# A recurrent scan by blocks on three engines: the order of its loop rewritten, and eleven products that nobody reads

## The chip, the cores and the metric

One Trainium2 chip, one launch on its eight cores. Each core computes one eighth of the output by itself; nothing is exchanged between cores. The metric is the device time of the slowest core, in microseconds. TensorE is PE in the rows, VectorE is DVE, ScalarE is ACT, GpSimd is POOL, SyncE (which issues the loads) is SP.

## What is computed

The reference, cut to what matters here:

```python
def step(h, xs):                     # a GRU over T = 1024 positions, 256 wide
    z = sigmoid(x_z + h @ U_z + v_z)
    r = sigmoid(x_r + h @ U_r + v_r)
    hh = tanh(x_h + r * h @ U + v_h)
    return (1 - z) * h + z * hh
logits = h @ gate_w.T                # 14 experts, the best 2 of each token
hh = gelu(einsum('nd,edf->nef', h, w1) + b1)
out = einsum('nef,efd->ned', hh, w2) + b2
x = x + clip(h + w0 * out[top0] + w1 * out[top1], -100, 100)
x = x + bitlinear_ffn(modulated(x))  # weights and activations rounded to few bits
```

A core owns 256 output tokens of one of the two sequences and runs all 1024 positions of the recurrence.

## The kernel before

The recurrence is not stepped. It is solved in passes: with the gates computed from the states of the pass before, a state is `keep * h + taken`, one scan along the positions, so each pass is a set of products, a set of activations and one scan. The 1024 positions are four blocks (0 to 3) of 256. The width of 256 is two halves of 128 partitions, so a product of one gate for one block is four matmuls of 128x256 (`products`, L344), with a high and a low 16-bit part of each operand where precision is wanted.

**Stages.** The kernel first makes the 16-bit parts and runs a first pass without products of states (n = 0 to 3), then three rough passes in 16 bit (n = 4 to 15). Then a loop is entered, whose body is run once where the result has settled, as in these runs. Its body runs three exact passes, E, D and F, over the four blocks. E is computed in full: `project` (x times W, three parts of four matmuls) and `exact` (eight matmuls). D and F only add the product of what the states moved by: `add` (four matmuls), and `undo` takes the D part back with the negated weights `u_neg`. After the loop come logits, the softmax and choice of two experts on VectorE, then 14 experts, which TensorE fills wholly, and a last feed-forward net.

**One block of one pass** goes round three engines. VectorE's `update` (L1138 or L1142) and `update_change` (L1153) give the product r*h or what it moved by; `change` (L1207) gives what h moved by; TensorE multiplies (L344); ScalarE applies tanh to each gate from PSUM (`gate_r`, `gate_z`, `gate_u`, two activations each, L764) and makes `keep` (L785); VectorE makes `taken` (`take`, L1161), copies the first column from the block before (`edge32`, L1180; for block 0 a memset and a multiplication by `real` that zeroes three columns, L1182 and L1185), and scans (`scan`, L1194). Block b of a pass needs the end of block b-1; pass D of a block needs pass E of it.

**Order.** Nothing is scheduled at run time. The order of each engine's work in the loop is a list written out by hand, and the tables SUMS, READ, TURNS, UPDATES, CHANGES and ENDS give the semaphore value that belongs to each step. A step whose wait is not yet met holds everything listed behind it on its engine. Four blocks can't all be in flight: a gate's sum for one block is a tenant of one of eight PSUM banks (TENANTS), and blocks 2 and 3 take over banks of blocks 0 and 1.

**Beside this**, ScalarE and VectorE split the weights of the first two experts in the loop (`early_split`, L790, and `early_low`, L1222); `low_x(b)` (L969) makes the low part of block b's input; GpSimd makes `u_neg` (L315); `moved(b)` (L425 and L426 on TensorE, L1212 on VectorE) and `moved_first` (L1217) measure how far the states moved, `flag_sums`, `flag_products` and `verdict` make of it a number that the last small product (L561) spreads, and `next_pass` (L1251) and `next_limit` make of that the loop's limit for each engine. At the end of the body TensorE projects two gates of block 0 for a next turn, which in these runs isn't wanted. `hT_hi`, `hT_lo` and `hT_all` are the states that the experts read.

## Time and profile before

| | |
|---|---|
| median of 3 runs | 232.06 us (230.85 to 243.76) |
| profiled execution, its own time | 232.31 us |
| span of the slowest core in it (core 0) | 230.8 us |
| spans of the other cores | 226.1 to 228.9 us |
| busy share of core 0: PE, DVE, ACT, POOL | 81%, 79%, 70%, 6% |
| mean granted TensorE clock of core 0 | 0.932 |

The first 56 us are loads, the first pass and the rough passes; the loop takes until some 126 us, the experts until some 205 us, the rest is the last net. A row of a timeline gives start, duration, engine, line, operation, what it writes and reads, how many instructions are merged in it, and in brackets how long the engine had been idle before it and what released it. The granted clock is 1.00 at the upper of TensorE's two levels (2.4 GHz) and 0.50 at the lower (1.2 GHz).

### The profile page before, as it was taken

Reading aid. Unit: us, or ns where it says so; the run is one execution under the profiler, and the core shown is the slowest. Engines: PE = TensorE matmul, PEld = TensorE weight load, DVE = VectorE, ACT = ScalarE, POOL = GpSimd, SP = SyncE. Lnnn points to the kernel's source line nnn. Section 1 sums busy time; section 2 is a strip of 40 time slices with the busy share of each in tenths; the row PEclk is TensorE's granted clock in tenths of the full one; section 3 lists DMA queues with packets and bytes.
Section 4 is the critical chain, followed back from the end, with each engine's and each line's share of the span. In section 5 each row is a group of like instructions: output and inputs, shape, how many; then the busy total and the mean of one; then the engine's idle time right before and its main releaser. Section 6 shows DMA issues by size and latency. Waiting matters only on the chain.

```text
span 230.8 us, 4633 instructions; the slowest of 8 cores (226.1 to 230.8 us)
## 1 busy us (share of the span) xinstructions
PE 186.2 (81%) x1411; PEld 145.3 (63%) x1412; DVE 183.3 (79%) x345; ACT 161.8 (70%) x300; POOL 13.4 (6%) x27
## 2 busy tenths in 40 slices
PE   0186979998959679866769969899999999995644
PEld 0064746665848558642556958688888888883322
DVE  0369679999997887988786475898999999967592
ACT  2348678887926857589275687678989978967551
POOL 7000000000430000000001204000000000000000
PEclk9999999999979979995695999999999999999985
DMA  4999980000029300000000799534620000000001
GB/s 121 272 291 355 311 295 30 3 1 0 3 80 327 141 4 0 3 0 0 0 1 3 243 291 365 175 111 145 216 104 0 0 3 3 1 1 0 3 0 45
DMA packets 4515, 22.77 MB, mean 99 GB/s; under 512 B 894, under 2 KB 1292, under 8 KB 2316
## 3 DMA queue, kind: packets, MB, share of 16 engines
q1 hardware_dynamic: 4348, 22.47, 29.6%
q8 instruction: 12, 0.20, 0.3%
q14 instruction: 11, 0.09, 0.2%
q10 hardware_dynamic: 144, 0.01, 0.0%
HBM read 22.21 MB, written 0.26 MB: 97 GB/s over the span
## 4 chain that ended last, share of the span: by engine, by line
PE 56%; DVE 17%; issue 11%; ACT 9%; DMA 4%; DVEq 1%; ACTq 0%; SPq 0%
PE bank L344 23%; PE bank L601 14%; PE bank L588 13%; DMA head<-in_first 4%; PE bank L339 3%; ACT room L764 2%; DVE room L1194 2%; ACT room L884 1%; DVE room L1496 1%; DVE pre_room L1142 1%; DVE pre_room L1207 1%; DVE pre_room L1153 1%; DVE room L1161 1%; DVE w_split_sb L1373 1%; DVE room L1435 1%
## 5 line engine op out<-in xcount | busy, mean ns | idle before, releaser
L344 PE MATMUL bank<-parts 128*128 128x256 f16 x216 | 34.7, 323 | 11.4 <-ACT parts L711 9.1
L764 ACT ACTIVATE room<-bank,vb_act 128x256 f32<-128x256 f32 x72 | 29.5, 471 | 20.1 <-PE bank L344 19.7
L601 PE MATMUL bank<-w_split_sb,room 128*128 128x256 f16 x312 | 36.2, 272 | 2.5 <-DVE room L1369 1.8
L344 PEld LDWEIGHTS bank<-parts 128*128 128x128 f16 x216 | 24.4, 116 | 18.4 <-issue 12.6
L601 PEld LDWEIGHTS bank<-w_split_sb,room 128*128 128x128 f16 x312 | 30.2, 98 | 6.7 <-issue 3.1
L588 PE MATMUL bank<-hT_hi,w_split_sb 128*128 128x256 f16 x224 | 33.7, 273 | 0.3 <-ACT room L889 0.3
L344 PE MATMUL bank<-pre_room,parts 128*128 128x256 f16 x144 | 23.1, 292 | 10.2 <-DVE pre_room L1207 6.2
L884 ACT ACTIVATE room<-bank,b_sb 128x256 f32<-128x256 f32 x56 | 23.2, 465 | 7.7 <-PE bank L588 6.3
L344 PEld LDWEIGHTS bank<-pre_room,parts 128*128 128x128 f16 x144 | 14.2, 103 | 16.8 <-issue 13.2
L588 PEld LDWEIGHTS bank<-hT_hi,w_split_sb 128*128 128x128 f16 x224 | 22.0, 99 | 3.0 <-issue 0.5
L344 PE MATMUL bank<-state,parts 128*128 128x256 f16 x160 | 22.8, 272 | 0.0
L588 PE MATMUL bank<-hT_lo,w_split_sb 128*128 128x256 f16 x112 | 21.4, 273 | 0.0
L1369 DVE TENSOR_TENSOR room<-room 128x1024 f16<-128x1024 f32 x13 | 15.9, 1222 | 6.2 <-ACT room L889 6.0
L1038 DVE TENSOR_TENSOR_SCAN state<-keep,taken 128x515 f16<-128x515 f16 x16 | 19.6, 1226 | 0.1
L1373 DVE SCALAR_TENSOR_TENSOR w_split_sb<-main,w_split_sb 128x1024 f16<-128x1024 f32 x16 | 19.2, 1219 | 0.4 <-ACT w_split_sb L874 0.2
L344 PEld LDWEIGHTS bank<-state,parts 128*128 128x128 f16 x160 | 15.6, 98 | 4.4
L889 ACT ACTIVATE room<-room 128x512 f16<-128x512 f32 x26 | 16.4, 630 | 2.4
L874 ACT ACTIVATE w_split_sb<-main 128x1024 f16<-128x1024 f32 x16 | 16.3, 1040 | 0.0
L1194 DVE TENSOR_TENSOR_SCAN room<-room 128x515 f32<-128x515 f32 x12 | 14.7, 1228 | 1.5 <-DVE room L1161 0.7
L1435 DVE SCALAR_TENSOR_TENSOR room<-bank,room 128x256 f32<-128x256 f32 x28 | 12.2, 476 | 2.3 <-PE bank L601 2.1
L588 PEld LDWEIGHTS bank<-hT_lo,w_split_sb 128*128 128x128 f16 x112 | 11.0, 98 | 1.3
L1161 DVE SCALAR_TENSOR_TENSOR room<-room 128x512 f32<-128x512 f32 x12 | 8.3, 688 | 2.8 <-ACT room L764 2.4
(195 smaller groups left out, 292.2 us busy)
## 6 DMA issues: line engine op xcount, KB each, us to landing
main<-in_w SPq DMA_DIRECT2D x10, 1024.0 KB, 12.1
head<-in_w SPq DMA_DIRECT2D x4, 1024.0 KB, 8.0
head<-in_first SPq DMA_DIRECT2D x2, 768.0 KB, 10.2
head<-in_first SPq DMA_DIRECT2D x2, 512.0 KB, 9.4
pre_room<-in_wgT SPq DMA_DIRECT2D x1, 1024.0 KB, 13.3
pre_room<-in_wuT SPq DMA_DIRECT2D x1, 1024.0 KB, 15.5
pre_room<-in_wdT SPq DMA_DIRECT2D x1, 1024.0 KB, 16.1
head<-in_uw SPq DMA_DIRECT2D x1, 768.0 KB, 13.6
```

Of the source, the lines that this page charges most:

```text
L344: last = mm(half_of(bank, m), weights[:, gt, k, m * P:(m + 1) * P], values[:, k], start=(first and k + m == 0), stop=True, skip_group_chec ...
L588: last = mm(p_up[e % 2][half][:, f % 2 * TOK:(f % 2 + 1) * TOK], w1_part(e, part)[:, k, f * P:(f + 1) * P], states[:, k], start=(i + k == ...
L601: last = mm(p_dn(e, t), values[:, e % 2, f, t * P:(t + 1) * P], w2_part(e, part)[:, f], start=(i + f == 0), stop=(i == 2 and f == KF - 1), ...
L764: last = A(values[:, SCANS[f"{p}{b}"] % 4, m], half_of(held(gt, b), m), ACT.Tanh, bias=vb_act[:, gt * KD + m:gt * KD + m + 1], scale=0.5 / ...
L874: A(w_part(e, which, 0), w_raw(e, which), ACT.Copy, scale=W_SCALE).then_inc(s["hi_made"], 1)
L884: A(hid[:, f], p_up[e % 2][half][:, f % 2 * TOK:(f % 2 + 1) * TOK], ACT.Gelu, bias=b1_sb[:, e, f:f + 1], scale=1.0 / PRE_SCALE).then_inc(s ...
L889: A(hid_hi[:, e % 2, 2 * half:2 * half + 2], hid[:, 2 * half:2 * half + 2], ACT.Copy).then_inc(s["hid32_made"], 1)
L1038: V.tensor_tensor_scan(flat(state16[:, n % NBL])[:, 0:SPAN], flat(keep16[:, n % 3])[:, 0:SPAN], flat(taken16[:, n % 2])[:, 0:SPAN], 0.0, A ...
L1194: scan_ = V.tensor_tensor_scan(flat(state32[:, b])[:, 0:SPAN], flat(keep[:, n % 4])[:, 0:SPAN], flat(taken[:, n % 3])[:, 0:SPAN], 0.0, ALU ...
L1369: V.tensor_tensor(hid_lo[:, e % 2], hid, hid_hi[:, e % 2], ALU.subtract).then_inc(s["hid_made"], 1)
L1373: V.scalar_tensor_tensor(out=w_part(e, which, 1), in0=w_raw(e, which), scalar=W_SCALE, in1=w_part(e, which, 0), op0=ALU.mult, op1=ALU.subt ...
L1435: V.scalar_tensor_tensor(out=acc[:, t], in0=p_dn(e, t), scalar=(gate_dn if e < NE - 1 else gate)[:, t, e:e + 1], in1=acc[:, t], op0=ALU.mu ...
```

## The change

The same three passes over the same blocks, with these edits:

- TensorE: the order of the steps in the loop is another; inputs of blocks are projected in parts between other steps; gates Z and U of block 0 are projected ahead of the loop, after n = 1 and n = 2, where before Z and R were, both after n = 2; at the end of the body the two projections for a next turn stand ahead of the last small product. `unread(6)` and `unread(5)` issue eleven matmuls of 128x512 into a bank that nobody reads then, the six ahead of `add("D", U_, 3)`, the five after `moved(0)`.
- `no_take` (two matmuls of 128x3) adds a large number to the first three columns of block 0's Z sums, which takes the place of the multiplication by `real`.
- `u_neg` is made by ScalarE ahead of the loop.
- VectorE: another order; `low_x(1)` stands at n = 5 and `low_x(3)` in the loop; two of the four `early_low` stand after the loop as `low_after`; `moved_first` reads a quarter of the columns; the states that the experts read are made in smaller pieces.
- ScalarE: another order to match, states of block 2 copied by itself.
- SP: the three weights of the last net are loaded before those of experts 8 and 9, and these two only once two experts' hidden values are there. The head buffer is laid out differently, with the same sizes.

```diff
@@ gpsimd
-            pool.wait_ge(s["u_lo_made"], 3)
-            g.tensor_scalar(u_neg[:], u_hi[:], -1.0, None, ALU.mult).then_inc(s["u_neg_made"], 1)
@@ scalar, ahead of the loop
+            A(u_neg[:], uw, ACT.Copy, scale=-W_SCALE).then_inc(s["u_neg_made"], 1)
@@ tensor, new functions
+            def no_take():
+                for m in range(KD):
+                    mm(half_of(held(Z_, 0), m)[:, 0:EDGE], ident_pad[:], pad16[:], start=False, stop=True, skip_group_check=True)
+            def unread(count):
+                pe.wait_ge(s["last_taken"], ENDS["F1"])
+                for _ in range(count):
+                    mm(p_flag[:], wx_hi[:, Z_, 0, 0:P], x_hi[:, 0], start=True, stop=True, skip_group_check=True)
@@ tensor, first pass
-                if n == NBL - 2:
-                    pe.wait_ge(s["w_lo_made"], 3)
+                if n == 1:
+                    pe.wait_ge(s["w_lo_made"], 1)
                     project(Z_, 0)
-                    project(R_, 0)
+                if n == 2:
+                    pe.wait_ge(s["w_lo_made"], 2)
+                    project(U_, 0)
@@ sync
             sp.wait_ge(s["loop_done"], 1)
-            for e in (SLOTS, SLOTS + 1):
-                sp.dma_start(raw(e), a["w12"][e]).then_inc(ld_e[e], 16)
             sp.dma_start(l1_raw[:, 0], a["wgT"]).then_inc(s["ld_wg"], 16)
             sp.dma_start(l1_raw[:, 1], a["wuT"]).then_inc(s["ld_wu"], 16)
             sp.dma_start(l1_raw[:, 2], a["wdT"]).then_inc(s["ld_wd"], 16)
+            sp.wait_ge(s["hid_made"], 2)
+            for e in (SLOTS, SLOTS + 1):
+                sp.dma_start(raw(e), a["w12"][e]).then_inc(ld_e[e], 16)
@@ vector, edge32 of block 0
-                    V.memset(taken[:, n % 3, :, 0:1], 0.0)
-                    take_made(p, b)
-                    counted(V.tensor_tensor(taken[:, n % 3, :, 1:RES], taken[:, n % 3, :, 1:RES],
-                                            real[:].unsqueeze(1).broadcast_to([P, KD, EDGE]), ALU.mult), f"edge {p}{b}")
+                    counted(V.memset(taken[:, n % 3, :, 0:1], 0.0), f"edge {p}{b}")
@@ vector, after the loop
+            low_after(1)
             dve.wait_ge(s["logits_made"], 1)
...
             V.tensor_tensor(dl[:], lg[:], row(0), ALU.subtract).then_inc(s["ex_asked"], 1)
+            low_after(3)
             dve.wait_ge(s["ex_made"], 1)
```

The lists of the loop's body after the change, TensorE's first (waits left out but for those that the prediction speaks of), then VectorE's, from the diff:

```
TensorE: project(Z1, parts 0 1) project(R1) project(R0, 0) project(U1, 0) project(R0, 1 2) exact(R0)
  exact(R1) exact(Z0) project(R2, 0) project(Z2, 0) exact(U0) project(U1, 1 2) project(R2, 1)
  project(Z1, 2) exact(Z1) exact(U1) project(Z2, 1) add(D,R0) project(R2, 2) exact(R2)
  project(Z2, 2) add(D,Z0) exact(Z2) add(D,U0) add(D,R1) add(D,Z1) undo(R0) add(F,R0) undo(U0)
  add(D,U1) undo(R1) undo(Z0) add(F,Z0) wait q_s F0, project(U2, 0) add(F,U0) project(U2, 1 2)
  exact(U2) wait last_taken F0, project(Z3, 0) project(R3, 0) add(F,R1) project(R3, 1 2)
  project(Z3, 1 2) exact(R3) wait d_h_s D2, project(U3, 0) add(D,R2) exact(Z3) project(U3, 1 2)
  exact(U3) add(D,Z2) undo(Z1) undo(U1) add(F,Z1) add(F,U1) add(D,U2) add(D,R3) add(D,Z3)
  undo(R2) unread(6) add(D,U3) moved(0) unread(5) add(F,R2) undo(R3) undo(U2) undo(Z2) moved(1)
  add(F,Z2) add(F,R3) undo(U3) moved(2) add(F,U2) undo(Z3) add(F,Z3) moved(3) add(F,U3)
  two flag sums, logits(0) project(Z0) no_take project(U0), last small product
VectorE: update E0, edge E0, update E1, low_x(3), take E0, scan E0, change D0, edge E1, early_low(0),
  update D0, take E1, update_change D0, scan E1, edge D0, change D1, take D0, update E2, scan D0,
  update D1, change F0, edge D1, update_change D1, early_low(2), update F0, update_change F0,
  take D1, scan D1, take F0, edge E2, edge F0, change F1, take E2, scan E2, update F1, change D2,
  scan F0, edge F1, update E3, update D2, update_change D2, update_change F1, take E3, edge E3,
  scan E3, change D3, take F1, take D2, scan F1, update D3, edge F2, edge D2, update_change D3,
  scan D2, moved_first, edge D3, change F2, take D3, moved(0), scan D3, change F3, update F2,
  moved(1), update_change F2, update F3, moved(2), update_change F3, take F2, moved(3),
  worst_change, scan F2, flag_sums, take F3, flag_products, edge F3, verdict, scan F3
```

Before, the steps on the way to the last blocks stood as `take F1, scan F1, update D3, update_change D3, moved_first, take D2, edge D2, moved(0), take D3, scan D2, ... change F2, scan D3`, and TensorE's end as `... add(F,U3) logits(0)`, the last small product, `project(R0) project(Z0)`. ScalarE's list is rearranged to the same order of blocks, and its copy of the early states (L846, L847) stands ahead of `gate_u D3`.

## Rows read from the trace of the kernel before

**Rows 1.** Windows of core 0: stretch, its us, busy PE, PEld, DVE, ACT, POOL, granted clock.

```profile
104.00:122.00 18.00, 12.45 (x72) 8.21 (x73) 15.03 (x30) 11.37 (x25) 0.00 (x0) 0.69 0.00 0
...
152.00:205.00 53.00, 52.84 (x484) 46.97 (x482) 49.52 (x60) 46.51 (x78) 0.00 (x0) 1.00 0.18 61
```

**Rows 2.** Timeline, first steps: start us, us, engine, line, operation.

```profile
21.48 1.53 ACT L737 ACTIVATE parts<-head 128x1536 f16<-128x1536 f32 x1
21.65 7.05 PE L344 MATMUL bank<-parts 128*128 128x256 f16 x46
...
27.92 0.84 ACT L717 ACTIVATE keep<-bank,vb_keep 128x256 f16<-128x256 f32 x2 [2.20 <-PE bank L344]
...
34.04 0.43 DVE L1030 TENSOR_TENSOR taken<-room 128x512 f16<-128x512 f16 x1 [1.09 <-ACT room L745]
```

**Rows 3.** Timeline, entry of the loop.

```profile
56.54 1.47 PE L344 MATMUL bank<-parts 128*128 128x256 f16 x12 [0.47 <-PEq L484]
...
60.90 4.29 DVE L969 SCALAR_TENSOR_TENSOR parts<-head,parts 128x512 f16<-128x512 f32 x2
...
61.14 4.39 POOL L315 TENSOR_SCALAR pre_room<-parts 128x1536 f16<-128x1536 f16 x1 [55.42 <-DVE parts L991]
...
65.12 0.68 DVE L1138 SCALAR_TENSOR_TENSOR rh_kept<-room,state 128x512 f16<-128x512 f32 x1
...
65.94 1.62 PE L344 MATMUL bank<-rh_kept,parts 128*128 128x256 f16 x8 [2.68 <-DVE rh_kept L1138]
```

**Rows 4.** Timeline, one hop over the three engines.

```profile
69.74 1.23 DVE L1194 TENSOR_TENSOR_SCAN room<-room 128x515 f32<-128x515 f32 x1 [0.17 <-DVE room L1185]
...
76.23 0.69 DVE L1153 SCALAR_TENSOR_TENSOR pre_room<-pre_room,rh_kept 128x512 f16<-128x512 f32 x1
...
77.07 1.20 PE L344 MATMUL bank<-pre_room,parts 128*128 128x256 f16 x8 [0.99 <-DVE pre_room L1153]
...
77.77 0.84 ACT L764 ACTIVATE room<-bank,vb_act 128x256 f32<-128x256 f32 x2 [0.75 <-PE bank L344]
...
78.71 0.69 DVE L1161 SCALAR_TENSOR_TENSOR room<-room 128x512 f32<-128x512 f32 x1
```

**Rows 5.** Timeline, blocks 1 and 3 to blocks 2 and 3.

```profile
99.88 1.23 DVE L1194 TENSOR_TENSOR_SCAN room<-room 128x515 f32<-128x515 f32 x1 [0.16 <-DVE room L1180]
...
101.21 0.69 DVE L1207 SCALAR_TENSOR_TENSOR pre_room<-room,state 128x512 f16<-128x512 f32 x1
101.82 0.68 DVE L1161 SCALAR_TENSOR_TENSOR room<-room 128x512 f32<-128x512 f32 x1
...
102.75 1.23 DVE L1194 TENSOR_TENSOR_SCAN room<-room 128x515 f32<-128x515 f32 x1 [0.24 <-DVE room L1161]
...
103.89 0.67 DVE L1142 SCALAR_TENSOR_TENSOR pre_room<-room 128x512 f32<-128x512 f32 x1
...
105.50 1.01 PE L344 MATMUL bank<-pre_room,parts 128*128 128x256 f16 x4 [2.42 <-DVE pre_room L1153]
...
106.61 0.84 ACT L764 ACTIVATE room<-bank,vb_act 128x256 f32<-128x256 f32 x2
```

**Rows 6.** Timeline, end of the loop.

```profile
121.70 5.30 PE L344 MATMUL bank<-parts 128*128 128x256 f16 x24
...
122.28 1.23 DVE L1194 TENSOR_TENSOR_SCAN room<-room 128x515 f32<-128x515 f32 x1
...
124.37 0.42 DVE L1344 TENSOR_TENSOR hT_lo<-hT_all,hT_hi 128x256 f16<-128x256 f32 x1
...
125.98 0.80 SPq L280 DMA_DIRECT2D main<-in_w  x2
...
126.79 0.87 PE L468 MATMUL bank<-gwT,hT_all 128*128 128x14 f32 x4
```

**Rows 7.** Timeline, start of the experts.

```profile
127.78 0.19 DVE L1377 TENSOR_SCALAR room<-bank 128x28 f32<-128x28 f32 x1 [2.98 <-PE bank L468]
...
133.39 1.22 DVE L1369 TENSOR_TENSOR room<-room 128x1024 f16<-128x1024 f32 x1 [1.64 <-ACT room L889]
```

More of the change, by code:

```diff
@@ L60 @@
 SUM_SCALE = 2.0 ** 16
+PAD = 2.0 ** 14
 TOL, FAR = 2.0 ** -20, 2.0 ** -13
@@ L470, in logits @@
                 return last
+            pe.wait_ge(s["w_lo_made"], 3)
             pe.wait_ge(s["ld_small"], 16 * 7)
-            pe.wait_ge(s["const_made"], 9)
+            pe.wait_ge(s["const_made"], 10)
+            pe.wait_ge(s["pads_made"], 1)
+            no_take()
             pe.sem_inc(s["hT_low"], NT)
@@ L505, in _ @@
                 add("D", U_, 0)
+                add("D", R_, 1)
                 add("D", Z_, 1)
                 undo(R_, 0)
-                exact(R_, 2)
-                add("D", R_, 1)
                 add("F", R_, 0)
-                undo(Z_, 0)
                 undo(U_, 0)
@@ L552, in _ @@
                 add("F", Z_, 3)
+                moved(3)
+                add("F", U_, 3)
                 pe.wait_ge(s["worst_s"], 1)
@@ L556, in _ @@
                 mm(p_flag[:, 0:1], ones[:], moved_5[:, NBL:NBL + 1], start=True, stop=True, skip_group_check=True).then_inc(s["flag_summed"], 1)
-                add("F", U_, 3)
                 pe.wait_ge(s["hT_made"], 1)
                 logits(0)
+                project(Z_, 0)
+                no_take()
+                pe.wait_ge(s["zt_s"], TURNS["F3"])
+                project(U_, 0)
                 pe.wait_ge(s["far_made"], 1)
                 mm(p_flag[0:1, 2:5], far[:, 2:3], ones[:, 0:3], start=True, stop=True, skip_group_check=True).then_inc(s["flag_summed"], 1)
-                project(R_, 0)
-                project(Z_, 0)
                 pe.sem_inc(s["far_made"], -1)
@@ L1007, in _ @@
             condition(2, R_)
+            V.tensor_scalar(pad16[:], real[:], -1.0, PAD, ALU.add, ALU.mult).then_inc(s["pads_made"], 1)
             dve.wait_ge(s["edges_made"], 9)
@@ L1090, in _ @@
                 V.tensor_tensor(q16[:, n % 2], rg16[:, n % 2], before16(n), ALU.mult).then_inc(s["q_s"], 1)
+                if n == NBL + 1:
+                    low_x(1)
                 if n == FIRST - 1:
@@ L1101, in _ @@
             low_u(Z_)
-            low_x(1)
             rough_take(FIRST - 1)
@@ L1107, in _ @@
             low_x(2)
-            low_x(3)
             given = [0]
@@ L1256, in _ @@
                 update("E", 0)
-                early_low(0)
+                edge32("E", 0)
                 update("E", 1)
-                early_low(1)
+                low_x(3)
                 take("E", 0)
-                edge32("E", 0)
                 scan("E", 0)
@@ L1264, in _ @@
                 edge32("E", 1)
+                early_low(0)
+                update("D", 0)
                 take("E", 1)
+                update_change("D", 0)
                 scan("E", 1)
-                update("D", 0)
-                update_change("D", 0)
+                edge32("D", 0)
                 change("D", 1)
-                early_low(2)
-                take("D", 0)
-                edge32("D", 0)
-                scan("D", 0)
-                change("F", 0)
-                update("D", 1)
-                update_change("D", 1)
-                update("E", 2)
+                take("D", 0)
+                update("E", 2)
+                scan("D", 0)
+                update("D", 1)
+                change("F", 0)
+                edge32("D", 1)
+                update_change("D", 1)
+                early_low(2)
                 update("F", 0)
-                edge32("D", 1)
                 update_change("F", 0)
@@ L1282, in _ @@
                 scan("D", 1)
-                change("F", 1)
                 take("F", 0)
                 edge32("E", 2)
+                edge32("F", 0)
+                change("F", 1)
                 take("E", 2)
-                edge32("F", 0)
                 scan("E", 2)
@@ L1291, in _ @@
                 scan("F", 0)
+                edge32("F", 1)
                 update("E", 3)
-                edge32("E", 3)
-                early_low(3)
                 update("D", 2)
```

214 lines of the change are left out of this document (120 added, 94 removed).

## The prediction, written before the changed kernel was run

> **What bounds the kernel now.** I read the windows first. In the experts, 152 to 205 us, TensorE is busy for 52.84 of 53 us at a granted clock of 1.00 [rows 1]: the change touches nothing that TensorE does there, so what it brings must come ahead of them. In 104 to 122 us no engine is full: VectorE 15.03 of 18 us, TensorE 12.45, ScalarE 11.37, and the clock is 0.69, that is half at 2.4 and most at 1.2 GHz [rows 1]. This is a ring of three engines that wait in turn. VectorE has the most work in the loop, so two things set its end: VectorE's work, and the hops in which it waits.
>
> The timelines give the size of each. One hop at the upper level: `update_change` starts at 76.23, its four products at 77.07 (0.84 later), ScalarE at 77.77 (0.70 later), VectorE's `take` at 78.71 (0.94 later): 2.48 in all [rows 4]. At the lower level ScalarE starts 1.11 behind the products, not 0.70 (105.50 to 106.61) [rows 5], 0.41 more. VectorE's own steps: 0.61 from a 128x512 step to the next (101.21 to 101.82), 0.93 from `take` to the scan that needs it, 1.14 from a scan to the next step, 1.33 to one that needs it [rows 5]. Twelve products take 1.47 us, which is 0.11 each and 0.15 at the end [rows 3]; 24 at the lower level take 5.30, 0.22 each [rows 6].
>
> Three places stand out. In the first pass ScalarE waits 2.20 us at 27.92 for TensorE, which works through 46 products in one go [rows 2], 24 of them `project(Z0)` and `project(R0)`. At the loop's entry the second and third of VectorE's steps `low_x` take 4.29 us together while GpSimd makes `u_neg` from 61.14 for 4.39 us [rows 3]; two such steps are 1.3 us elsewhere, so some 2.9 us are lost, and `update E0` starts at 65.12 only. And at the end 24 projections run from 121.70 for 5.30 us at the lower level, and logits at 126.79 stand behind them though VectorE's last step ended at 124.37 + 0.42 = 124.79 [rows 6].
>
> **The change, part by part.** I walk the three new lists by hand with these prices, all at the upper level first, and count low levels afterwards. Times are in the clock of the profile before, so that the rows can be set beside them.
>
> *First pass.* `project(Z0)` moves ahead of n = 2, into a wait for ScalarE and the loads; `project(U0)`, 12 products, stays ahead of n = 3. So 12 of 24 products go, 12 x 0.11 = 1.3 us, from a wait of 2.20 us: -1.3 (0 if they run at the lower level and hold n = 2 up, -1.8 if the clock rises sooner for it). `low_x(1)`, 0.68, goes into VectorE's wait of 1.09 at 34.04 [rows 2]: nothing, and 0.68 if that cover were gone. I keep the -1.3 apart and count the loop from the same 56.54.
>
> *Entry.* `u_neg` on ScalarE reads 1536 columns, as does L737, 1.53 us [rows 2]; it ends near 58.2, the table load and one split end near 60.6. TensorE from 56.7 does 36 products (Z1, R1, R0, U1) = 3.9, then `exact(R0)` 0.9: gate R0 at 61.75, `update E0` at 62.7 instead of 65.12; ScalarE is free by then. VectorE is ready at 60.9. `exact(Z0)`, projections, then `exact(U0)` at 64.1, its gate at 65.2, `take E0` at 66.2, scan E0 at 67.1 instead of 69.74: -2.6, with `low_x(3)` hidden in VectorE's wait ahead of `take E0`. The multiplication by `real` and its wait go three times; `no_take` adds two products of three columns, each below the 0.11 of a product of 256 columns, at most 0.2 where TensorE is full. If `no_take` waited for something late it would hold the loop, but its pads are made in the first 20 us.
>
> *E0 to E3.* TensorE is full from 56.7 to 72.8, 144 products. Then: change D0 68.5, update D0 70.9, scan E1 72.9, change D1 74.2, take D0 74.8, scan D0 76.0, change F0 77.8. TensorE has nothing left at 76.4 and waits to 78.6, 2.2 us. Update F0 80.2 (it stands behind `early_low(2)`), scan D1 82.6, take F0 84.0, take E2 85.7, scan E2 86.6, scan F0 89.0, update D2 91.3, take E3 93.9, scan E3 94.9 instead of 99.88: -5.0. The -2.4 beyond the entry is what the order closes; the old order held `update E2` and `update F0` behind waits.
>
> *Change-over, blocks 2 and 3.* Change D3 96.2, scan F1 98.0 instead of 102.75: -4.8. Here `take D2` stands ahead of scan F1 and `early_low(3)` (two splits a 1.2) is out of the loop, `moved_first` reads a quarter (0.68 to some 0.2). `update_change D3` 100.0, scan D2 at 100.6, change F2 102.1. `unread(6)`: TensorE is done with `undo(R2)` at 98.3 and `add(D,U3)` can't start before 100.8, a wait of 2.5 us; a wide product is twice 0.11, six are 1.3: covered. At the lower level they are 2.6, 0.1 over. `unread(5)`: between `moved(0)` (to 101.7) and `add(F,R2)` (102.9, behind change F2) lie 1.2 us; five are 1.1: covered; at the lower level 2.2 and `moved(0)` itself later, 1 to 2 us over. Behind them are queued all F products of blocks 2 and 3, and behind these `update F2`. Then take D3 102.7, scan D3 103.9, change F3 105.2, update F2 105.8, update F3 107.6, take F2 109.5, scan F2 110.9, scan F3 113.4 instead of 122.28: -8.9. VectorE is full here but for some 1 us, so this stretch is its work, and the 4.1 beyond F1 are: `moved_first` and two edges 0.7, `take D2` and its scan brought forward, and hops at the upper level.
>
> *End.* The 24 projections now stand ahead of the last small product, and it ahead of `next_pass`: `add(F,U3)` 110.1, flag sums 111.2, logits(0) 111.8, 24 products to 114.4, small product 114.5, while scan F3 ends at 114.6. So they hide exactly, at the upper level; what is late next is VectorE's tail (hT parts, limits), to 116.7. Leaving the loop costs from 124.79 to SP's issue at 125.98, 1.2 us [rows 6]; logits(1) can start near 117.2. `low_after(1)` starts at 117.9 in VectorE's old wait of 2.98 [rows 7], but this wait has shrunk with the projections: it ends at 119.1, and 119.1 against 127.78 is -8.7. `low_after(3)` adds 0.9 to the chain that leads to L1369, which had waited 1.64 [rows 7]: covered, 0.9 if not. SP's loads change places between queues that nobody waits for here; the load of expert 8 has three experts' time, 15 us, over its need.
>
> *Sum, all at 2.4 GHz:* -8.7 - 1.3 = -10.0.
>
> *Low levels.* In the profile the clock has fallen behind waits of TensorE of 2 us and more (2.68 at 65.94, 2.42 at 105.50) [rows 3, 5]. The new order has one such, to 78.6; if the next 4 us are low, `add(F,Z0)` to `exact(U2)`, 14 groups, reach scan E2 late by 1.5. Behind 98 us the two unread groups leave TensorE almost no wait to 104.7; I count 0.7 for what is left. At the end sparse groups of four come before the projections as they did before 121.70, where all 24 were low: 2.6 more with nothing to hide them; I count half of it, 1.3. Together +3.5. This is the term that I trust least; its ends are 0 and 5.5.
>
> Forecast: 232.31 - 10.0 + 3.5 = **225.8 us**. The profiled run's own time, 232.31, is 0.25 above the median of 232.06, and 1.5 above the span of 230.8, which start and end add and which the change doesn't touch; I keep the 225.8.
>
> **The rule that speaks against it.** The eight cores are all dense in 152 to 205 us, and core 0 was granted 1.00 there [rows 1]. The Trainium skill, TensorE: Matmul & The Clock Gate, Part 1, says that once three cores of a die run dense matmuls the die falls to 13/16 of the clock, 1.95 GHz. A change that fills TensorE's waits on all cores would then pay in the loop: 144 products in a row at 0.135 instead of 0.11 us are 3.6 us more, an estimate by that page. The trace speaks against it.
>
> **Rivals.**
> - *A, the clock holds throughout* (the unread products do all that they can): the sum without low levels, 222.3. For it: TensorE's waits in the last third are filled. Against: the wait to 78.6 is left, and the sparse end.
> - *B, new waits take the place of the old.* The walk lets VectorE run nearly without a gap for 50 us; one step listed a little too early holds all behind it, as `update F0` behind `early_low(2)`. If each of the ten scans from D0 to F3 comes 0.35 us later than the walk has it, one seventh of a hop, 3.5 us of the gain are lost: 229.3. That the unread products don't raise the clock belongs here: some 2 us (five hops of 0.41), 227.8. For it: such walks leave out small waits.
> - *C, slower.* The low level spreads into the stretch in which TensorE is full, 56.7 to 72.8: each of 144 products costs 0.11 more and all of it lies on the path. From some 60 low products the forecast's gain is gone, from some 100 it is slower by over 2%; at 144, 15.8 us are added: 241.6. In the profile before, the 12 products at 56.54 were at the upper level [rows 3], and the wait ahead of the stretch is shorter than any that preceded a fall, which speaks against.
> - *D, a common limit on all cores' clock*: the loop's dense stretch dearer by a fourth, 144 x 0.025 = 3.6 us on the forecast, 229.4. The granted 1.00 with all cores full [rows 1] speaks against.
>
> **How the numbers follow.** Forecast 0.60 (its own range 223.5 to 228), A 0.16, B 0.17, C 0.05, D 0.02. The range takes in A and most of B: 221.5 to 230. No change within 2% is 227.4 to 236.7, about what a measurement of this kernel can tell. Faster by over 2%: A, and five sixths of the forecast, 0.68 with a little of B. Slower by over 2% is C less its milder part, 0.04; the rest, 0.28, is within 2%.
>
> **What would show it.** `update E0` near 62 us in the new clock less 1.3, with no VectorE step of 4 us beside GpSimd; ScalarE's wait of 2.20 down to about 0.9; scan E0, E3, F1, F3 at 1.3 less than 67.1, 94.9, 98.0 and 113.4, late by what low levels add; the unread products inside waits with `add(F,R2)` released by change F2 and not by them; the clock of the stretch before the projections near 1.00; logits(1) some 10 us earlier. The experts' stretch should keep its length. Wrong would be: a new wait of ScalarE or TensorE over 2 us in the walk's full stretches, projections at 0.22 us each with the small product behind them, or L1369 later behind `low_after`.

## The result and the profile after

The changed kernel takes 223.93 us (median of 4 runs, 223.17 the fastest); its ratio to the kernel before, taken from runs that alternate on one chip, is **0.9664, 95% interval 0.9579 to 0.9749**. On 232.06 us that is 224.3 us, 1.5 below the forecast and inside its range. One run of the four took 245.27 us, with one die at a mean clock of 0.80 to 0.82; the kernel before has such runs too, and the ratios leave them out. A second measurement of the same file gives 0.9639 (0.9613 to 0.9665), which is 223.7 us. The runs below are read against that one; a difference of 0.004 in ratio (0.9 us) or less isn't settled by times alone.

Core 4 is the slowest of the profiled execution. First the spans, of three of the cores.

```profile
core 0: 219.1 us, clock 0.974
...
core 4: 221.6 us, clock 0.959
...
core 7: 221.0 us, clock 0.967
```

Core 0 of before had 230.8 us at 0.932. The windows of core 4 answer to [rows 1]: stretch, its us, busy PE, PEld, DVE, ACT, POOL, granted clock.

```profile
56.00:72.00 16.00, 15.64 (x143) 13.49 (x140) 11.58 (x19) 12.98 (x26) 0.00 (x0) 1.00 0.56 198
76.00:80.00 4.00, 2.92 (x15) 2.13 (x16) 3.49 (x7) 1.54 (x5) 0.00 (x0) 0.65 0.02 6
96.00:112.00 16.00, 13.25 (x94) 8.80 (x95) 15.65 (x29) 12.26 (x29) 0.00 (x0) 1.00 0.00 1
...
118.00:122.00 4.00, 4.00 (x24) 2.88 (x22) 3.27 (x10) 2.88 (x6) 2.92 (x3) 0.57 0.77 242
```

The last third of the loop was at 0.69 with VectorE busy for 15.03 of 18 us [rows 1] (that is 11 of the 18 us at the lower level; the prediction's "half at 2.4" was too high); it is now at 1.00 with VectorE busy for 15.65 of 16. Ahead of the last net the low level is left at two places on this core, 76 to 80 and 118 to 122 us.

The timeline of core 4, first pass and entry, answers to [rows 2, 3].

```profile
26.14 0.84 ACT L753 ACTIVATE keep<-bank,vb_keep 128x256 f16<-128x256 f32 x2 [0.32 <-PE bank L349]
...
55.05 1.48 ACT L832 ACTIVATE pre_room<-head 128x1536 f16<-128x1536 f32 x1
55.20 4.09 PE L349 MATMUL bank<-parts 128*128 128x256 f16 x36 [0.71 <-PEq L505]
...
61.20 0.69 DVE L1180 SCALAR_TENSOR_TENSOR rh_kept<-room,state 128x512 f16<-128x512 f32 x1 [1.82 <-ACT room L800]
...
65.63 1.23 DVE L1232 TENSOR_TENSOR_SCAN room<-room 128x515 f32<-128x515 f32 x1 [0.24 <-DVE room L1203]
```

ScalarE's wait of 2.20 is 0.32; the loop's first product comes at 55.20 instead of 56.54; `u_neg` (L832) is on ScalarE and no VectorE step takes 4 us; `update E0` comes at 61.20 and not at 65.12, scan E0 at 65.63 and not at 69.74. Then the one long wait that the walk had foreseen, ahead of `add(F,R0)`:

```profile
77.08 0.96 PE L349 MATMUL bank<-pre_room,parts 128*128 128x256 f16 x4 [2.06 <-DVE pre_room L1245]
77.83 1.06 PE L349 MATMUL bank<-pre_room 128*128 128x256 f16 x4
```

Four products take 1.06 us behind it, where 0.60 is usual. The change-over with the unread products (L433), which answers to [rows 5]:

```profile
97.80 1.46 PE L433 MATMUL bank<-parts 128*128 128x512 f16 x6
...
100.22 0.60 PE L349 MATMUL bank<-pre_room,parts 128*128 128x256 f16 x4 [0.96 <-DVE pre_room L1195]
...
101.09 1.24 PE L433 MATMUL bank<-parts 128*128 128x512 f16 x5
...
102.26 0.60 PE L349 MATMUL bank<-pre_room,parts 128*128 128x256 f16 x4
```

Six of them leave 0.96 us of their wait. The five leave none, and `add(F,R2)` stands right behind; it isn't late, as `change F2` lets it go only at about the same time (it runs from 101.42 to 102.11). The end of the loop and the start of the experts answer to [rows 6, 7]:

```profile
112.64 1.47 PE L349 MATMUL bank<-parts 128*128 128x256 f16 x12
...
113.05 1.23 DVE L1232 TENSOR_TENSOR_SCAN room<-room 128x515 f32<-128x515 f32 x1
...
116.47 0.59 PE L486 MATMUL bank<-gwT,hT_all 128*128 128x14 f32 x4 [2.24 <-PEq L253]
116.72 1.23 DVE L1259 SCALAR_TENSOR_TENSOR w_split_sb<-main,w_split_sb 128x1024 f16<-128x1024 f32 x1 [1.07 <-DVEq L253]
117.87 0.18 DVE L1418 TENSOR_SCALAR room<-bank 128x28 f32<-128x28 f32 x1
118.28 1.06 PE L624 MATMUL bank<-hT_hi,w_split_sb 128*128 128x256 f16 x4
...
120.38 0.82 ACT L925 ACTIVATE room<-bank,b_sb 128x256 f32<-128x256 f32 x2
...
125.12 2.78 PE L637 MATMUL bank<-w_split_sb,room 128*128 128x256 f16 x24 [1.14 <-DVE room L1409]
```

The projections take 1.47 per twelve and not 5.30 for 24; the logits (L486) come at 116.47 and not at 126.79. TensorE's 2.24 and VectorE's 1.07 us ahead of them are put down to no other engine (PEq, DVEq L253, the last step of the loop's body). They are not the same thing: the first 1.0 of TensorE's 2.24 us passes until VectorE has made TensorE's limit (at 115.25), and only the 1.2 behind that is TensorE leaving the loop, as much as the 1.2 from VectorE's last step to SP's issue in the kernel before [rows 6].

**Where the time went.** I put four milestones on all eight cores: scan E0, scan F3, hidden(0) (the first Gelu of the experts) and down(0), the first 24 products behind it. Slowest core against slowest core (core 0 before, core 4 after):

| stretch | before | after | gain |
|---|---|---|---|
| start to scan E0 | 69.74 | 65.63 | 4.11 |
| scan E0 to scan F3 | 52.54 | 47.42 | 5.12 |
| scan F3 to hidden(0) | 8.02 | 7.33 | 0.69 |
| hidden(0) to down(0) | 4.46 | 4.74 | -0.28 |
| down(0) to the end of the span | 96.04 | 96.48 | -0.44 |
| sum | 230.8 | 221.6 | 9.2 |

The loss of 0.44 in the last row goes with the clock in the last net: from 203 to 211 us core 4 is granted 0.57, where cores 3 and 6, granted 0.79, take 95.6 us for this stretch.

Over the eight cores the mean of E0 to F3 falls from 51.60 to 46.82. It has two values after the change, 46.44 to 46.49 on cores 0, 1, 3, 5, 6 and 47.40 to 47.42 on cores 2, 4, 7: the difference of 0.97 is made behind the wait before `add(F,R0)`. Cores 1 to 7 of before stood at 50.57 to 52.41.

### The profile page after: what moved, and what is told of

It is laid out like the page before. It is cut to its first block, busy times and chain, and to the rows that moved or that the text cites. A ratio compares the mean times of both kernels' runs of the same rounds, so it can differ in the third digit from the quotient of the medians.

```text
span 221.6 us, 4672 instructions; the slowest of 8 cores (218.7 to 221.6 us)
## 1 busy us (share of the span) xinstructions
PE 185.3 (84%) x1427; PEld 144.4 (65%) x1427; DVE 179.9 (81%) x343; ACT 163.6 (74%) x303; POOL 11.3 (5%) x27
## 4 chain that ended last, share of the span: by engine, by line
PE 58%; DVE 15%; issue 11%; ACT 9%; DMA 4%; DVEq 1%; PEld 0%; PEldq 0%; ACTq 0%; SPq 0%
PE bank L349 22%; PE bank L637 14%; PE bank L624 13%; DMA head<-in_first 4%; PE bank L344 3%; ACT room L800 2%; DVE room L1232 2%; PE bank L713 2%; ACT room L925 1%; PE bank L730 1%; PE bank L449 1%; DVE room L1203 1%; DVE pre_room L1245 1%; DVE w_split_sb L1413 1%; DVE room L1477 1%
## 5 line engine op out<-in xcount | busy, mean ns | idle before, releaser
L349 PE MATMUL bank<-parts 128*128 128x256 f16 x216 | 30.6, 299 | 10.2 <-ACT parts L747 8.6
L624 PE MATMUL bank<-hT_hi,w_split_sb 128*128 128x256 f16 x224 | 34.8, 280 | 0.3 <-ACT room L930 0.3
L349 PEld LDWEIGHTS bank<-parts 128*128 128x128 f16 x216 | 22.8, 109 | 15.0 <-issue 11.0
L349 PE MATMUL bank<-pre_room,parts 128*128 128x256 f16 x144 | 21.7, 279 | 6.6 <-DVE pre_room L1245 5.5
L349 PE MATMUL bank<-state,parts 128*128 128x256 f16 x160 | 22.4, 272 | 0.0
L349 PEld LDWEIGHTS bank<-pre_room,parts 128*128 128x128 f16 x144 | 13.6, 99 | 13.0 <-issue 9.9
L624 PE MATMUL bank<-hT_lo,w_split_sb 128*128 128x256 f16 x112 | 22.0, 279 | 0.0
L349 PEld LDWEIGHTS bank<-state,parts 128*128 128x128 f16 x160 | 15.6, 97 | 4.4
```

The costliest lines, as they stand in the source:

```text
L349: last = mm(half_of(bank, m), weights[:, gt, k, m * P:(m + 1) * P], values[:, k], start=(first and k + m == 0), stop=True, skip_group_chec ...
L624: last = mm(p_up[e % 2][half][:, f % 2 * TOK:(f % 2 + 1) * TOK], w1_part(e, part)[:, k, f * P:(f + 1) * P], states[:, k], start=(i + k == ...
```

## Experiments

Theory 1 was the prediction's: new order, earlier entry and a held clock, each on the path where the walk puts it. The rivals doubt each step in turn. Every kernel below ran in five rounds beside the kernel before, in three groups. The changed kernel itself was in the first group only, with `no_unread`, `uneg_gpsimd` and `project_behind`; the others are set against it through their ratios to the kernel before.

**The same file again.**

> The changed kernel, unedited, so that the others of this group stand beside it on the same chip. Its earlier runs gave 223.2 to 224.3 us and 0.966 of before; the same is expected, 0.960 to 0.972.

Measured 0.9639 (0.9613 to 0.9665), 222.81 us. Scan E0 to F3 was 46.43 to 46.48 on four cores and 47.41 on the other four: the two values come back, on other cores.

**Without the unread products.**

```diff
-                unread(6)
...
-                unread(5)
```

> The changed kernel without the eleven wide products. Theory 1 (they hold the clock at 2.4 GHz through the change-over): without them the granted clock falls to 0.50 for some stretch between 100 and 112 us, as it did before the change (0.50 in 104 to 112 us), and five or so hops cost 0.41 us more each: +2 us, 226, ratio to before about 0.975. Rival (the clock holds because the rearranged order has fewer and shorter waits of TensorE; the products are idle ballast): the clock stays at 1.00 there and the time is that of the changed kernel within 0.3 us, or 0.1 us less.

Measured 0.9785 (0.9757 to 0.9813), 226.56 us: 0.0146 of 232.06, **3.4 us slower** than with them. Windows of core 1, then rows of its timeline:

```profile
96.00:100.00 4.00, 1.75 (x16) 1.34 (x16) 4.00 (x8) 3.59 (x8) 0.00 (x0) 1.00 0.00 0
100.00:108.00 8.00, 7.10 (x36) 4.38 (x34) 6.44 (x11) 3.68 (x9) 0.00 (x0) 0.57 0.00 0
```

```profile
99.62 0.60 PE L349 MATMUL bank<-pre_room,parts 128*128 128x256 f16 x4 [2.25 <-DVE pre_room L1193]
...
101.67 1.01 PE L349 MATMUL bank<-pre_room,parts 128*128 128x256 f16 x4 [0.90 <-DVE pre_room L1243]
...
107.04 1.57 ACT L798 ACTIVATE room<-bank,vb_act 128x256 f32<-128x256 f32 x4 [2.90 <-PE bank L349]
```

Without the six, TensorE waits 2.25 us, then 0.90; from 100 to 108 us it is granted 0.57, and at the end of that ScalarE waits 2.90 us for it. On this core E0 to F3 takes 49.69. Its clock had also fallen at 76 us, as it does on half of the cores of the changed kernel, so it is set against the 47.42 of such a core: 2.27 longer, and scans F1, D2 and D3 are no later than there. The clock fell on all eight cores somewhere between 97 and 101 us, and they lost between 0.4 (core 3, 46.85) and 2.3, 1.5 in the mean. On cores 0 and 4 the low level also reached the projections (F3 to hidden(0) 9.0 and 10.3 instead of 7.33), the loss that the prediction had booked for the changed kernel. In the mean of the cores the span is 2.1 us longer (221.7 against 219.6); the slowest of eight, which the time is, moves by more.

**Twice as many of them.**

```diff
-                unread(6)
+                unread(12)
...
-                unread(5)
+                unread(10)
```

> The changed kernel with twelve and ten unread wide products instead of six and five. At 0.213 us each the twelve would end 0.1 us after the release of add(D,U3), the ten 0.9 us after the release of add(F,R2). Theory (TensorE has slack behind them: update F2 stood 1.3 us behind its gate): scan F3 moves by under 0.5 us, ratio 0.964 to 0.966. Rival (each product that outlasts its wait lies on the path): +1.0 us and more, ratio 0.968 or above. If the eleven hold the clock only in part, the double may instead gain where two cores still fell.

Measured 0.9747 (0.9712 to 0.9783), 226.24 us: 2.5 us slower than the changed kernel, nearly as bad as none. The timeline of core 0:

```profile
97.66 2.75 PE L433 MATMUL bank<-parts 128*128 128x512 f16 x12
...
100.25 0.60 PE L349 MATMUL bank<-pre_room,parts 128*128 128x256 f16 x4
...
101.12 2.32 PE L433 MATMUL bank<-parts 128*128 128x512 f16 x10
...
103.28 0.60 PE L349 MATMUL bank<-pre_room,parts 128*128 128x256 f16 x4
...
103.97 0.84 ACT L800 ACTIVATE room<-bank,vb_act 128x256 f32<-128x256 f32 x2 [1.67 <-PE bank L349]
...
112.06 2.57 PE L349 MATMUL bank<-parts 128*128 128x256 f16 x12
...
114.52 2.01 PE L349 MATMUL bank<-parts 128*128 128x256 f16 x12
```

The twelve just fit into their wait. The ten don't: `add(F,R2)` comes at 103.28, 2.16 behind their start instead of 1.17 (102.26 - 101.09), and D3 to F2 is 8.24 instead of 7.32 long. What outlasts a wait lies on the path, nearly one for one: 0.92 for 0.99, on all eight cores.

That is 0.9 of the 2.5 us. The rest is the clock. On cores 0, 1, 3 and 7 it falls between 110 and 112 us, and the last two rows are the projections there, at the lower level for the most part, with the last small product behind them: F3 to hidden(0) is 8.95 to 8.98 on these four and 7.33 on the other four, 1.6 more. Whether the ten late products have a part in that fall isn't shown.

**`u_neg` back on GpSimd, in the new order.**

```diff
+            pool.wait_ge(s["u_lo_made"], 3)
+            g.tensor_scalar(u_neg[:], u_hi[:], -1.0, None, ALU.mult).then_inc(s["u_neg_made"], 1)
...
-            A(u_neg[:], uw, ACT.Copy, scale=-W_SCALE).then_inc(s["u_neg_made"], 1)
```

> The changed kernel with the negated weights made by GpSimd again, behind the low parts of U. Theory: GpSimd's 4.4 us step blocks VectorE's steps of two SBUF operands at the loop's entry, low_x(2) ends late by some 3 us, update E0 starts 2 to 3 us later, and nothing later makes it up: +2.5 us, ratio about 0.977. Rival: the first gates come from TensorE and ScalarE at 61.2 us anyway, which leaves VectorE 1.8 us of wait there, so only 1 us reaches the end: ratio about 0.970.

Measured 0.965 (0.963 to 0.9671), 223.39 us: 0.3 us, within what can't be told. Core 0:

```profile
56.49 4.39 POOL L323 TENSOR_SCALAR pre_room<-parts 128x1536 f16<-128x1536 f16 x1 [50.29 <-DVE parts L1033]
...
58.77 2.39 DVE L1181 SCALAR_TENSOR_TENSOR rh_kept<-room,state 128x512 f16<-128x512 f32 x2 [1.83 <-ACT room L803]
...
62.77 0.69 DVE L1204 SCALAR_TENSOR_TENSOR room<-room 128x512 f32<-128x512 f32 x1 [1.01 <-ACT room L803]
```

The collision is there: two steps take 2.39 us, where two such together took 1.29 elsewhere, 1.1 lost. But it falls ahead of a wait, and `take E0` still waits 1.01 us for ScalarE. The mean of scan E0 over the cores is 64.79, against 64.51 and 64.14 in the two executions of the changed kernel, which is 0.3 to 0.7 later.

**`u_neg` on ScalarE, in the old order** (the kernel before with that one edit).

```diff
-            pool.wait_ge(s["u_lo_made"], 3)
-            g.tensor_scalar(u_neg[:], u_hi[:], -1.0, None, ALU.mult).then_inc(s["u_neg_made"], 1)
...
+            A(u_neg[:], uw, ACT.Copy, scale=-W_SCALE).then_inc(s["u_neg_made"], 1)
```

> The kernel before with one part of the change alone: the negated weights come from ScalarE ahead of the loop, not from GpSimd. With the change's order that part was worth 0.5 us at most (its reversal left the time within the interval). Theory: in the old order the stall is on the path, since update E0 stood behind it (65.1 us) and every later step behind that; ScalarE's gate R0 comes 1.5 us later for the step it now makes first, so update E0 starts at some 63.5: 1.6 us sooner, and what the clock gives back at 66 to 70 us where it had fallen on half of the cores: -1.5 to -2.5 us, ratio 0.990 to 0.994. Rival (the stall was hidden by another wait in the old order too): ratio 1.000, scan E0 within 0.2 us of where it was.

Measured 0.9877 (0.9841 to 0.9912), 228.94 us: **2.9 us faster** than before. Scan E0 is 1.4 earlier in the mean of the cores (66.94 against 68.30), and E0 to F3 is 1.2 shorter (50.42 against 51.60). For the second half the windows of core 0 show one difference: 64 to 68 us is granted 1.00, where before had 0.78 behind its wait of 2.68 [rows 3]. The other cores bear it out: on the five cores of before whose clock fell there (0, 1, 3, 6, 7) E0 to F3 took 51.93 to 52.55, on the three where it didn't 50.58 to 50.80; with the edit it falls there on none, and all eight take 49.92 to 50.76. So the same edit is worth 2.9 us in the old order and 0.3 in the new, each to within some 0.8.

**Both projections behind n = 2 again.**

```diff
-                if n == 1:
-                    pe.wait_ge(s["w_lo_made"], 1)
+                if n == 2:
                     project(Z_, 0)
-                if n == 2:
```

> The changed kernel with both projections ahead of the loop (Z0 and U0, 24 products) after n = 2, where before the change Z0 and R0 were. Theory: the 12 products that go back into the wait of ScalarE cost 12 x 0.11 = 1.3 us, and all later steps shift by it: ratio 0.9695 where the changed kernel has 0.964. Rival (the first 56 us end with VectorE's rough passes, which absorb it): nothing, and ScalarE's wait at the first gate of n = 3 is longer without effect.

Measured 0.9734 (0.9699 to 0.9769), 225.55 us: 2.2 us slower. On core 0 ScalarE's wait is back to 1.57 us (`[1.57 <-PE bank L349]` at 24.59), scan E0 is 1.07 later in the mean of the cores (65.58 against 64.51; 1.4 against the 64.14 of the other execution), and E0 to F3 is unchanged (46.45 to 47.43). The traces account for 1.1 to 1.4 of the 2.2; the rest may be chance of the slowest core, which stays open.

**The projections behind the last small product.**

> The changed kernel with the two projections of the next turn (24 products) and no_take put behind the last small product, as before the change; the wait for the last Z gate stays ahead of it. Theory: the small product is then released by the verdict, 0.2 to 0.5 us sooner, which VectorE doesn't need since it scans until 114.2; the projections end at 114.1 + 2.7 = 116.7 at 2.4 GHz and delay logits(1), which started at 116.5, by 0.2 to 0.5 us, or by 3 us if the clock has fallen to 1.2 GHz as it had in the profile before. So: +0.3 us at the upper level, ratio 0.967; +3 us at the lower, ratio 0.979. Rival (their place brings nothing): equal to the changed kernel within 0.2 us.

Measured 0.9675 (0.9642 to 0.9707), 224.12 us: 0.8 us slower. It depends on the clock. Core 0, then core 3:

```profile
109.86 1.48 PE L349 MATMUL bank<-parts 128*128 128x256 f16 x12
...
112.86 0.59 PE L486 MATMUL bank<-gwT,hT_all 128*128 128x14 f32 x4 [0.16 <-issue]
```

```profile
111.25 0.19 PE L596 MATMUL bank<-ones,far 128*1 128x3 f32 x2 [1.75 <-DVE far L1288]
111.37 2.01 PE L349 MATMUL bank<-parts 128*128 128x256 f16 x12
...
113.27 2.59 PE L349 MATMUL bank<-parts 128*128 128x256 f16 x12
...
115.69 0.52 PE L486 MATMUL bank<-gwT,hT_all 128*128 128x14 f32 x4
```

Projections at the upper level hide beneath the 2.2 us that TensorE pauses at the loop's end: F3 to hidden(0) is 7.20 on core 0, no more than with the change (7.33). Behind the wait of 1.75 us four of the eight cores ran them low, and there it is 8.82 to 8.84, 1.5 more; cores 4 and 7, low for a shorter part, have 7.72. The place ahead of the small product is an insurance against the clock, not a gain by itself.

**The low parts back in the loop.**

```diff
+                early_low(1)
...
+                early_low(3)
...
-            low_after(1)
...
-            low_after(3)
```

> The changed kernel with the two low parts low_after(1) and low_after(3) back in the loop, one behind early_low(0), one behind update E3. Theory: VectorE bounds the loop, so two steps of 1.15 us cost 2.3 us there, less where it had been waiting (0.6 us ahead of update D0, 0.3 ahead of update D2), and give back 0.75 at the first logits step, which low_after(1) delays: +0.8 to +1.6 us, ratio 0.967 to 0.971. Rival (VectorE has room, the hops bound it): both are hidden, and the time is 0.7 us shorter: ratio 0.961.

Measured 0.9617 (0.9583 to 0.965), 223.11 us: not slower, if anything 0.5 us faster. The two steps of 1.22 us in the loop lengthen E0 to E1 by 0.34 and F0 to E3 by 0.24 (6.09 and 6.11, from 5.75 and 5.87); F3 to hidden(0) is 6.63 instead of 7.33. So moving them out cost at the experts' start what it gave in the loop.

**Products in the wait ahead of `add(F,R0)`.**

```diff
+            def add_zeros(gt, b, count):
+
+                for i in range(count):
+                    mm(half_of(held(gt, b), i % KD), u_neg[:, gt, 0, 0:P], zeros16[:], start=False, stop=True, skip_group_check=True)
...
+                add_zeros(R_, 0, 14)
```

> Fourteen products by a tile of zeros are accumulated into the sums of gate R of block 0, between the step that undoes them and the step that adds to them, where TensorE waited 2.06 us (the changed kernel, slowest core) and its clock then showed 0.65 from 76 to 80 us on four of the eight cores. At 0.109 us each they take 1.5 us. Theory 1 (keeping TensorE busy in this wait keeps its clock, as the eleven unread products do in theirs): granted clock 1.00 in the stretches from 72 to 84 on all cores, the way from scan E0 to scan F3 46.4 to 46.5 us on all of them instead of 47.4 on those that fell, and 0.3 to 0.8 us off the time: ratio 0.958 to 0.962. Theory 2 (the cores that fell have slack elsewhere, or the slowest core is one that did not fall): the clock is held and the time is the same as the changed kernel's, ratio 0.963 to 0.965. Theory 3: the products delay the next ones as the doubled unread products did, +0.3 to +0.9 us, ratio 0.965 to 0.968.

Measured **0.9603 (0.9577 to 0.9628)**, 222.32 us, the fastest of all, 0.8 us below the changed kernel. The windows of core 7, first of the changed kernel, then of this one:

```profile
76.00:80.00 4.00, 3.90 (x21) 2.95 (x22) 3.76 (x6) 2.20 (x5) 0.00 (x0) 0.58 0.02 6
```

```profile
76.00:80.00 4.00, 3.40 (x30) 2.85 (x31) 3.69 (x5) 2.99 (x7) 0.00 (x0) 1.00 0.02 6
```

```profile
74.35 1.69 PE L439 MATMUL bank<-zeros,pre_room 128*128 128x256 f16 x14
76.58 0.60 PE L350 MATMUL bank<-pre_room,parts 128*128 128x256 f16 x4 [0.53 <-DVE pre_room L1253]
```

The last fence is core 5: the fourteen leave 0.53 us of the wait, nothing is late, and E0 to F3 is 46.45 to 46.48 on **all eight** cores. One execution alone would not show that the fill does it, since in that of `project_behind` no core fell either, with the wait unfilled. Together they do: in the nine executions of kernels with this wait unfilled, each 2.06 us long, 32 of 72 cores fell behind it, and in the two with it filled (this one and the last below) none of 16. What that is worth in time is less sure: the mean span of the cores is 218.8 us against 219.6 and 219.8, and the interval of the time still touches that of the changed kernel.

**Unread products at the loop's end.**

```diff
+                for _ in range(9):
+                    mm(p_moved[:], wx_hi[:, Z_, 0, 0:P], x_hi[:, 0], start=True, stop=True, skip_group_check=True)
```

> Nine more unread products of 128x512 (0.22 us each, 2.0 us in all) go into TensorE's wait of 2.24 us at the loop's end. Theory 1 (the low clock at the experts' start, 0.53 and 0.61 from 118 to 122 us, is due to that wait and the products behind it are on the path): granted clock 1.00 there, the first products of the experts 0.59 instead of 1.06 us for four; hidden(0) is held by the table load of ScalarE at about the same time as before, so at most 0.5 us is gained: ratio 0.961 to 0.964. Theory 2 (the wait is not time in which TensorE has its instructions yet, as it is leaving the loop: the products then come behind the wait and not in it): the small products and logits(1) come up to 2 us later and the time is 1 to 2 us longer, ratio 0.968 to 0.972.

Measured 0.9635 (0.9608 to 0.9661), 223.15 us: nothing. The wait can be filled: core 7 shows the nine and the logits at the same distance from the small product as without them (116.00 - 113.57, against 116.47 - 114.03 on core 4 of the changed kernel).

```profile
113.57 0.19 PE L599 MATMUL bank<-ones,far 128*1 128x3 f32 x2
113.69 2.12 PE L601 MATMUL bank<-parts 128*128 128x512 f16 x9
116.00 0.59 PE L486 MATMUL bank<-gwT,hT_all 128*128 128x14 f32 x4 [0.19 <-issue]
...
124.67 4.45 PE L639 MATMUL bank<-w_split_sb,room 128*128 128x256 f16 x24 [2.83 <-DVE room L1411]
```

The last row tells why it brings nothing. With the clock up, the experts' first 48 products are done 1.7 us sooner, but down(0) waits for VectorE's `hidden_low(0)` (L1411), which hangs on the Gelu and its table: TensorE waits 2.83 us instead of 1.14, and its next 24 products take 4.45 us instead of 2.78. All eight cores waited 2.8 us here; seven took 4.05 to 4.45, and have 96.7 to 97.7 us from there to the end, where core 0, which took 2.78, has 95.6. In the changed kernel itself core 5 shows the same:

```profile
121.86 4.45 PE L637 MATMUL bank<-w_split_sb,room 128*128 128x256 f16 x24 [2.83 <-DVE room L1409]
```

It was so on its cores 0, 2, 5, 7, whose up(0) and up(1) ran high; on cores 1, 3, 4, 6, low there, the wait was 1.14 to 1.16 and down(0) took 2.78. The low level is moved from a place where it is covered to one where it isn't.

**The low parts later behind the loop.** `low_after(1)` goes behind the step that feeds the router's exponential, `low_after(3)` behind `hidden_low(0)`.

> Only VectorE's order behind the loop: low_after(1) stands behind the step that feeds the router's exponential instead of ahead of it, and low_after(3) behind the first expert's hidden_low(0). Theory 1 (the 0.75 us by which low_after(1) holds up lg is on the path to the experts' start): lg, the exponential and the table load for Gelu come 0.7 us sooner, hidden(0) too, and the time is 0.5 to 0.8 us shorter: ratio 0.960 to 0.962. Theory 2 (the products of block 1 and 3 need their low parts, which now come later, at the same time): up(0) waits for them and nothing is gained, ratio 0.963 to 0.967.

Measured 0.9644 (0.9616 to 0.9671), 223.06 us: nothing. The first part did what theory 1 said, F3 to hidden(0) is 6.61 to 6.64 on all cores, 0.7 less. The second took it back. Core 6:

```profile
121.89 1.23 DVE L1409 TENSOR_TENSOR room<-room 128x1024 f16<-128x1024 f32 x1 [0.79 <-ACT room L930]
123.03 1.22 DVE L1259 SCALAR_TENSOR_TENSOR w_split_sb<-main,w_split_sb 128x1024 f16<-128x1024 f32 x1
...
128.56 1.22 DVE L1409 TENSOR_TENSOR room<-room 128x1024 f16<-128x1024 f32 x1 [0.17 <-DVE room L1448]
```

From `hidden_low(0)` to `hidden_low(1)` are 6.67 us instead of 5.54: the 1.22 us step now stands on VectorE's way where VectorE doesn't wait. Theory 2's mechanism (products waiting for low parts) wasn't it, though its time was.

**The last three together.**

> The last three edits together. Theory 1 (each is on the path at another place): -0.5 us from the clock in the loop, -0.7 us from lg, and -0.3 us from the clock at the experts' start, about 1.5 us less than the changed kernel: ratio 0.956 to 0.959. Theory 2 (only one of them bites, or the unread products behind the loop cost what the low parts give): ratio 0.961 to 0.970, the sum of what the three show alone.

Measured 0.9622 (0.9594 to 0.965), 222.94 us: theory 2. E0 to F3 is 46.45 to 46.49 on all cores, F3 to hidden(0) 6.66, and `hidden_low(0)` to `hidden_low(1)` 6.7: -1.0 where the clock had fallen, -0.7, +1.1.

## Why the prediction was right, and where it wasn't

- **The walk at 2.4 GHz held.** It gave 46.3 us from scan E0 to scan F3 (113.4 - 67.1); five cores show 46.44 to 46.49. It held on the way too: scans E3, F1 and D3 were walked at 27.8, 30.9 and 36.8 behind scan E0, and core 0 has them at 27.73, 30.87 and 36.64.
- **First pass, -1.3: right.** The loop's first product came 1.34 us sooner, and with both projections behind n = 2 scan E0 came 1.1 to 1.4 later.
- **Entry, -2.6: right in size, half right in its cause.** Scan E0 is at 65.63, where 67.1 - 1.3 = 65.8 was predicted. The prediction put it down to the collision with GpSimd. In the old order removing that brings scan E0 forward by 1.4 in the mean of the cores; the new order alone, with the collision left in, by 3.5 (68.30 to 64.79), of which the first pass is 1.3. So the order alone brings most of this gain, since it has a VectorE wait behind the collision, and `u_neg` on ScalarE adds 0.3 to 0.7.
- **The unread products: right.** They lie in their waits (0.96 us left, and none). "Some 2 us" for their clock (five hops of 0.41) were 0.4 to 2.3 in the change-over, by core. That the time moved by 3.4 is at least in part what the "some 2 us" left out: without them the low level reaches the projections on two cores, 1.7 and 3.0 us more there.
- **Low levels, +3.5: the step that failed in size.** Behind the wait ahead of `add(F,R0)`, 1.5 was booked and 0.97 measured, on three of the cores and in the second execution on four; in the change-over 0.7 was booked and 0 measured (96 to 112 us at 1.00); at the projections 1.3 was booked and 0 measured. So the slowest core lost 1.0 in place of 3.5, up to the start of the experts. What the prediction didn't see is down(0), where four other cores lost 1.67 behind a wait of 2.8, and the last net.
- **The end, -8.7 against scan F3's -8.9: too dear by 0.9.** `low_after(1)` was placed at 117.9, 4.5 behind scan F3. VectorE left the loop sooner and began it 3.67 behind (116.72 - 113.05), 0.25 behind the start of the logits. It does hold lg up, by 0.7, which the kernels that take it away there show (7.33 down to 6.63).
- **`low_after(3)`, covered by 1.64: right.** `hidden_low(0)` still waits 0.59; moved on by one step it cost 1.1. **`early_low(3)` as 1.2 out of a full VectorE: wrong.** Each of the two costs 0.24 to 0.34 in the loop, since VectorE still had waits there: on core 1 of the changed kernel 0.65 us between scans E0 and E1 and 0.25, 0.47 and 0.17 between F0 and E3, of which 0.17 is left with the two steps in.
- **Not foreseen:** 0.28 us from hidden(0) to down(0). It is one pause of ScalarE, 0.37 instead of 0.09 us between the second Gelu and the copy behind it. Of the kernels in the new order it is absent only in the one with `u_neg` on GpSimd (4.46 to 4.48); but in the old order with `u_neg` on ScalarE it is absent too (4.46 to 4.47), so that edit by itself isn't its cause, which stays open.
- **The close total is in part luck.** At the router's first step (L1418) core 4 has gained 127.78 - 117.87 = 9.9 us, where the forecast had 10.0 - 3.5 = 6.5: 2.5 of the difference are the low levels, 0.9 the end. Behind it 0.7 were lost (0.28 and 0.44) that the sum put at nothing.

Rival A (222.3) had the clock nearly right up to the experts and lacks the 0.97 there; adding that to its sum gives 223.3, and 223.7 to 224.3 were measured. Rival B's slips of 0.35 us a scan didn't happen. Rival C asked for a low level in the full stretch: 56 to 72 us shows 1.00 at 15.64 of 16 us busy. Rival D, the common limit: the same row speaks against it, with all eight cores in that stretch. The Trainium skill, TensorE: Matmul & The Clock Gate, Part 1, states that a die falls to 13/16 of the clock once three of its cores run dense matmuls; no stretch of dense work in the profiled executions was granted that, not even 152 to 205 us of the kernel before, 1.00 on all eight cores [rows 1].

## What to carry to other kernels

Fill a wait of TensorE with products that nobody reads, but size them from the wait's own row: eleven were worth 3.4 us, and twenty-two lost 2.5 of it, 0.9 because what outlasts the wait is on the path and 1.6 because the clock fell later, in the projections. Before you speed up a stretch, look who is waited for behind it; if the time only makes the next wait longer, the clock can fall there, and a covered low level becomes an uncovered one. And price an edit in the order in which it will stand: the same move of one step was worth 2.9 us in the old order and 0.3 in the new.

## What the runs showed of the hardware

- The fall of the clock behind a wait is not the same on all cores. Behind the same wait of 2.06 us, three cores of eight fell in one execution of the changed kernel and four in the other; over nine executions it was none to five of eight, 32 of 72 in all. Behind waits of 2.8 us it was four of four in the changed kernel and seven of eight with the filled exit; behind 2.12 us, some did and some didn't.
- Leaving a loop whose bound is read at run time takes TensorE 1.2 us from the moment its limit is made (115.25 to 116.47) and VectorE 1.07 us. Products queued ahead of the exit run beneath that and the wait for the limit at no cost (9 of 128x512 in 2.12 us, logits no later).
- Beside a GpSimd step of 4.39 us on 128x1536 f16, one VectorE step of 128x512, 0.68 us elsewhere, is stretched until the GpSimd step is nearly over: from 58.77 to 60.55 beside 56.49 to 60.88 (`uneg_gpsimd`, core 0), and from 61.50 to 65.20 beside 61.14 to 65.53 (the kernel before, core 0) [rows 3]. In both the price is what is left of the GpSimd step when the VectorE step starts, less 0.3 for its end and the step's own time.
